# Attention and routed experts on one core: values in two visits, keys in a ring, diagonal masks on VectorE

### Which function is being tuned?

```python
qkv = layernorm(x) @ W_qkv
attn = einsum('bhqd,bhkd->bhqk', q, k) * scale + alibi_bias      # -inf above the diagonal
attn = softmax(attn, axis=-1)
out = einsum('bhqk,bhkd->bhqd', attn, v)
x = x + out @ W_out
x = x + experts(layernorm(x))                                    # top 8 of 64, plus a shared expert
```

### Which lines change?

The masks of the tiles on the diagonal are no longer added by products on TensorE, but by VectorE, in one instruction with the maximum. The value products of a full-width step come in two visits of 256 columns, the first behind the first pair of scores of the next step, the second behind its second pair; the third and fourth tile of a step now stand together ahead of the second pair. Keys lie in a ring of 11 chunks instead of two sets of 8, each chunk with its own position rows loaded, and the queries share the space that the expert weights take later. x is loaded by GpSimd's queue and added at another place in GpSimd's program.

```diff
-            keys = sb(before_weights, "keys", [P, 2, 2, T], F32R)
+            keys = sb(before_weights, "keys", [P, K_KEPT, 2, QB], F32R)
...
-                last = nc.tensor.matmul(into[:, 0:QB - hidden], queries[rows, u % QUERIES_KEPT, l, n * P:(n + 1) * P],
-                                        keys[rows, u % 2, l, key_slot(u, r) * QB + hidden:(key_slot(u, r) + 1) * QB],
-                                        start=True, stop=True)
-                if r == 0:
-                    for c in range(2):
-                        last = nc.tensor.matmul(into[:, c * HALF:(c + 1) * HALF], masks[half:half + HALF, c, :],
-                                                eye[half:half + HALF, :], start=False, stop=True, skip_group_check=True)
-                return last
+                return nc.tensor.matmul(into[:, 0:QB - hidden], queries[rows, u % QUERIES_KEPT, l, n * P:(n + 1) * P],
+                                        keys[rows, (chunks_before[u] + r) % K_KEPT, l, hidden:QB], start=True, stop=True)
...
-            def mix_step(u, i):
+            def mix_columns(u, i, first, end):
+
+                k = step_key(i)
+                at = (chunks_before[u] + k // TB) % V_KEPT
+                for j in range(HJ):
+                    last = nc.tensor.matmul(mix[VW * j:VW * (j + 1), first:end], vals[:, at, k % TB, VW * j:VW * (j + 1)],
+                                            probs[:, i % PROBS, j, first:end], start=(i == 0),
+                                            stop=(i == n_steps(u) - 1), skip_group_check=True)
+                return last
+
+            def mix_in_two(i):
+
+                return i > 0 and step_width(i) == QB
...
                     score_pair(u, i, 0)
-                    for tile in parts[2]:
+                    step_before = (u, i - 1) if i else (u - 1, n_steps(u - 1) - 1)
+                    if step_before[0] >= 0 and mix_in_two(step_before[1]):
+                        start_mix(*step_before)
+                    for tile in parts[2] + parts[3]:
                         score_tile(*tile)
                     score_pair(u, i, 1)
-                    for tile in parts[3]:
-                        score_tile(*tile)
-                    if i:
-                        mix_step(u, i - 1)
-                    elif u:
-                        mix_step(u - 1, n_steps(u - 1) - 1)
+                    if step_before[0] >= 0:
+                        end_mix(*step_before)
...
+            def diagonal_max(n, j, scores):
+
+                width = QB - n * P
+                return nc.vector.tensor_tensor_reduce(scores, scores, diagonal[:, 0:width], 1.0, LOWEST,
+                                                      ALU.add, ALU.max, maxima[:, n, j:j + 1, 0])
+
             def max_tile(v, t):
                 r, n, j, hidden = mixed_tile_of(t)
                 dve.wait_ge(tile_filled, tile_place(v, t) + 1)
+                if r == 0:
+                    diagonal_max(n, j, tile_bank(v, t)[:, 0:QB - hidden]).then_inc(tiles_maxed, 1)
+                    return
```

More of the change, by code:

```diff
@@ L60 @@
 MASKED = -1e30
+LOWEST = -3e38
 E, TOPK, GROUPS, TOPG = 64, 8, 8, 4
@@ L113, in constants @@
         q_rows[n] = -part[:, None]
-    k_rows = np.zeros((PARTS + MAX_ROWS, HJ, T), np.float32)
-    k_rows[0:PARTS] = np.arange(T)
+    k_rows = np.zeros((PARTS + MAX_ROWS, HJ, K_KEPT * QB), np.float32)
+    k_rows[0:PARTS, :, 0:T] = np.arange(T)
     for n in range(MAX_ROWS):
@@ L119, in constants @@
     lowest = round_bf16(np.float32(MASKED))
-    masks = np.zeros((P, 4, P), np.float32)
+    masks = np.zeros((P, 2, P), np.float32)
     for c in range(2):
         row = p[:, None] % HALF + c * HALF
-        masks[:, c] = np.where(row < p[None, :], lowest, 0)
-        masks[:, 2 + c] = np.where(p[None, :] < row, lowest, 0)
+        masks[:, c] = np.where(p[None, :] < row, lowest, 0)
+    diagonal = np.where(np.arange(QB)[None, :] < p[:, None], np.float32(MASKED), np.float32(0))
     tri = np.tile((np.arange(GROUPS)[None, :] < np.arange(GROUPS)[:, None]).reshape(1, -1), (P, 1))
@@ L130, in constants @@
         "c_masks": bf16_bits(masks),
+        "c_diagonal": diagonal.astype(np.float32),
         "c_eye": bf16_bits((p[:, None] % HALF == np.arange(HALF)[None, :]).astype(np.float32)),
@@ L285, in pair_users @@
     return users
[L288 to L297, removed]
 QUERIES_KEPT = 4
@@ L302 @@
 PROBS = 4
+K_KEPT = 11
 def build(nc, x, w_qkv, w_out, gate_w, e_bias, w_packed, s_gate, s_up, s_down,
-          c_q_rows, c_k_rows, c_ident, c_masks, c_eye, c_before, c_tri, c_slot, c_ids, c_spare,
+          c_q_rows, c_k_rows, c_ident, c_masks, c_diagonal, c_eye, c_before, c_tri, c_slot, c_ids, c_spare,
           out):
@@ L315, in build @@
     q_rows_d = dram("q_rows", [PARTS, H, QB], F32)
-    k_rows_d = dram("k_rows", [PARTS + MAX_ROWS, HJ, T], F32)
+    k_rows_d = dram("k_rows", [PARTS + MAX_ROWS, HJ, K_KEPT * QB], F32)
     v_d = dram("v_padded", [T, H * VW], F32)
@@ L335, in build @@
         with ExitStack() as before_weights:
-            keys = sb(before_weights, "keys", [P, 2, 2, T], F32R)
+            keys = sb(before_weights, "keys", [P, K_KEPT, 2, QB], F32R)
             probs = sb(before_weights, "probs", [P, PROBS, HJ, QB])
+            queries = sb(before_weights, "queries", [P, QUERIES_KEPT, 2, QB], F32R)
         weights = sb(kernel_scope, "weights", [P, W_KEPT, W_ROW])
@@ L348, in build @@
             with ExitStack() as scope:
-                attend_and_route(nc, scope, sb, sem, x, w_out, e_bias, q_rows_d, k_rows_d, c_masks, c_eye, c_before,
+                attend_and_route(nc, scope, sb, sem, x, w_out, e_bias, q_rows_d, k_rows_d, c_masks, c_diagonal, c_eye, c_before,
                                  c_tri, c_slot, c_ids, c_spare, qk_d, v_d, slots_d, acc_d,
-                                 pair, ring, mix, ident, g_t, sg_t, su_t, sd_t, keys, probs, weights, w_in, w_packed)
+                                 pair, ring, mix, ident, g_t, sg_t, su_t, sd_t, keys, probs, queries, weights, w_in, w_packed)
         with ExitStack() as scope:
@@ L371, in project @@
 def project(nc, scope, sb, sem, x, w_qkv, gate_w, s_gate, s_up, s_down, c_ident, c_q_rows, c_k_rows,
-            q_rows_d, k_rows_d, qk_d, v_d, pair, single, mix, misc, ident, g_t, sg_t, su_t, sd_t):
+                        q_rows_d, k_rows_d, qk_d, v_d, pair, single, mix, misc, ident, g_t, sg_t, su_t, sd_t):
     MC = 2 * D // P
@@ L608, in _, with attend_and_route @@
             blocks(dve, body)
-def attend_and_route(nc, scope, sb, sem, x, w_out, e_bias, q_rows_d, k_rows_d, c_masks, c_eye, c_before, c_tri,
+def attend_and_route(nc, scope, sb, sem, x, w_out, e_bias, q_rows_d, k_rows_d, c_masks, c_diagonal, c_eye, c_before, c_tri,
                      c_slot, c_ids, c_spare, qk_d, v_d, slots_d, acc_d, pair, ring, mix, ident, g_t, sg_t, su_t, sd_t,
-                     keys, probs, weights, w_in, w_packed):
-    queries = sb(scope, "queries", [P, QUERIES_KEPT, 2, QB], F32R)
-    masks = sb(scope, "masks", [P, 4, P], BF16)
+                     keys, probs, queries, weights, w_in, w_packed):
+    masks = sb(scope, "masks", [P, 2, P], BF16)
+    diagonal = sb(scope, "diagonal", [P, QB])
     eye = sb(scope, "eye", [P, HALF], BF16)
@@ L684, in attend_and_route @@
     kept = sb(scope, "kept", [P, TB, E])
-    place_e = sb(scope, "place", [P, TB, E])
-    place_k = sb(scope, "place_k", [P, TB, E])
+    place_e, place_k = e_logit1, allowed0
     slot8 = sb(scope, "slot8", [P, TB, TOPK])
@@ L689, in attend_and_route @@
     index8 = sb(scope, "index8", [P, TB, TOPK], I32)
-    k_in = [[sem(scope, f"k_in{n}_{c}") for c in range(NB)] for n in range(2)]
+    k_in = [sem(scope, f"k_in{n}") for n in range(K_KEPT)]
     v_in = [sem(scope, f"v_in{n}") for n in range(V_KEPT)]
     q_in = [sem(scope, f"q_in{n}") for n in range(QUERIES_KEPT)]
-    rows_in = [sem(scope, f"rows_in{n}") for n in range(2)]
+    rows_in = sem(scope, "rows_in")
     masks_in = sem(scope, "masks_in")
+    diagonal_in = sem(scope, "diagonal_in")
     consts_in = sem(scope, "consts_in")
@@ L726, in attend_and_route @@
     Q_LOADS = 2 * (len(Q_PART) + 1)
-    K_LOADS = 2 * len(K_PART)
+    K_LOADS = 2 * (len(K_PART) + 1)
     CHAIN = 2
@@ L732, in attend_and_route @@
     chunks_before = [before(n_chunks, u) for u in range(UNITS + 1)]
+    chunks = [(u, r) for u in range(UNITS) for r in range(n_chunks(u))]
     users = pair_users()
@@ L795, in _ @@
             sp.dma_start(eye[:], c_eye.bitcast(BF16)).then_inc(masks_in, 16)
+            sp.dma_start(diagonal[:], c_diagonal).then_inc(diagonal_in, 16)
             q_rows = qk_d[:, 0:D].rearrange("s (g l a d) t -> s g a d l t", g=HG, l=2, a=2)
@@ L798, in _ @@
             q_slopes = q_rows_d.rearrange("s (g l a) t -> g a s l t", g=HG, l=2, a=2)
-            k_consts = k_rows_d.rearrange("s (l a) t -> a s l t", l=2, a=2)
+            k_places = k_rows_d[0:PARTS].rearrange("s (l a) t -> a s l t", l=2, a=2)
```

(128 more changed lines are left out.)

### Where does the old version spend its time?

The page is one execution under the profiler, slowest core; times in us unless marked ns, Lnnn a source line. Parts: engine busy times, 40 slices in busy tenths (PEclk is TensorE's granted clock), DMA queues, the critical chain, the costliest instruction groups (busy, mean ns, idle before and its releaser), DMA issues. The chain is left out here.

```text
span 2436.8 us, 37559 instructions
## 1 busy us (share of the span) xinstructions
PE 2130.8 (87%) x13854; PEld 1091.7 (45%) x13854; DVE 1666.9 (68%) x3388; ACT 1267.5 (52%) x1640; POOL 594.3 (24%) x579
## 2 busy tenths in 40 slices
PE   7858999999999999999999999999998885287880
PEld 4524344344444444444444444444444454266660
DVE  4578988887888888888788878777765645122221
ACT  2202766776666666666666666665564542032230
POOL 2400010112000032000400041024032236567772
PEclk9955999999999999999999998998998977699995
DMA  6872344445222242222322132222221206199987
GB/s 217 307 150 65 121 132 129 126 136 161 67 55 62 56 119 85 62 61 57 101 64 60 52 93 63 52 62 75 54 77 45 76 14 228 56 203 228 185 149 232
DMA packets 213820, 264.30 MB, mean 108 GB/s; under 512 B 37562, under 2 KB 138596, under 8 KB 213544
## 3 DMA queue, kind: packets, MB, share of 16 engines
q1 hardware_dynamic: 173672, 202.34, 29.3%
q0 software_dynamic: 38288, 54.87, 9.8%
q10 hardware_dynamic: 1680, 4.72, 0.5%
HBM read 174.98 MB, written 119.47 MB: 121 GB/s over the span
## 5 line engine op out<-in xcount | busy, mean ns | idle before, releaser
L1248 DVE TENSOR_REDUCE maxima<-ring 128x1 f32<-128x512 f32 (+3 forms) x2176 | 1279.2, 638 | 341.8 <-PE ring L918 178.3
L1111 ACT ACTIVATE probs<-pair 128x1024 f32<-128x1024 f32 (+3 forms) x1152 | 1043.6, 952 | 364.4 <-PE pair L947 286.1
L918 PE MATMUL ring<-keys,queries 50*128 50x512 f32 (+3 forms) x2176 | 775.2, 465 | 53.2 <-DVE maxima L1248 28.2
L918 PEld LDWEIGHTS ring<-keys,queries 50*128 50x128 f32 x2176 | 324.8, 189 | 661.4 <-DVE maxima L1248 511.6
L971 PE MATMUL mix<-probs,vals 128*32 128x512 f32 (+3 forms) x4608 | 586.0, 581 | 0.0
L947 PE MATMUL pair<-queries,keys 58*128 58x512 f32 (+3 forms) x2304 | 561.9, 429 | 18.0 <-ACT gate_up L1152 9.5
L947 PEld LDWEIGHTS pair<-queries,keys 58*128 58x128 f32 x2304 | 295.7, 191 | 106.4 <-issue 33.2
L1237 POOL DMA_INDIRECT slots<-rows,index x256 | 251.2, 981 | 156.7 <-DVE index L1451 79.9
L1223 POOL TENSOR_TENSOR total_in<-total,chosen 128x64 f32<-128x64 f32 x8 | 2.8, 353 | 972.4 <-DVE chosen L1414 972.4
L1641 POOL DMA_INDIRECT acc<-ye,slot_n x128 | 197.5, 1543 | 86.5 <-ACT ye L1599 54.7
L971 PEld LDWEIGHTS mix<-probs,vals 128*32 128x32 f32 x4608 | 91.4, 108 | 129.1 <-issue 106.7
(11 more groups left out here) (153 smaller groups left out, 1523.7 us busy)
## 6 DMA issues: line engine op xcount, KB each, us to landing
keys<-qk_parts SPq DMA_DIRECT2D x864, 64.0 KB, 2.4
vals<-v_padded SPq DMA_DIRECT2D x144, 256.0 KB, 2.9
weights<-in_experts SPq DMA_DIRECT2D x64, 384.0 KB, 6.7
slots<-empty POOLq DMA_DIRECT2D x64, 324.0 KB, 2.9
slot_n<-slots SPq DMA_DIRECT2D x64, 324.0 KB, 3.7
qk_parts<-parts SPq DMA_DIRECT2D x32, 512.0 KB, 2.9
queries<-qk_parts SPq DMA_DIRECT2D x192, 64.0 KB
v_padded<-vpad SPq DMA_DIRECT2D x8, 1024.0 KB, 5.0
```

Source lines behind the costliest of these rows:

```text
L918: last = nc.tensor.matmul(into[:, 0:QB - hidden], queries[rows, u % QUERIES_KEPT, l, n * P:(n + 1) * P], keys[rows, u % 2, l, key_slot(u, ...
L1111: nc.scalar.activation(probs[:, i % PROBS, 2 * l:2 * l + 2, 0:n], pair_of(("scores", u, i, l))[:, :, 0:n], ACT.Exp).then_inc(pair_taken, 1)
L1248: nc.vector.tensor_reduce(maxima[:, n, j:j + 1, r], tile_bank(v, t)[:, 0:QB - hidden], AX.X, ALU.max).then_inc(tiles_maxed, 1)
```

### How fast was the old version?

| | |
|---|---|
| median of 3 runs | 2437.07 us (2427.11 to 2439.99) |
| the profiled execution | 2438.54 us, span 2436.8 us |
| TensorE busy | 2130.8 us (87%) |
| VectorE busy | 1666.9 us (68%) |
| ScalarE busy | 1267.5 us (52%) |
| GpSimd busy | 594.3 us (24%) |

### Faster or slower?

Faster: a run takes 3.1% less time than it did.

The kernel takes 2354.5 us after the change (median of 4 runs, 2352.96 to 2365.52), against 2433.48 us before (4 runs, 2427.11 to 2439.99): a ratio of 0.9685 with a 95% interval of 0.9644 to 0.9727. The profiled execution took 2354.43 us, with a span of 2352.7 us. The first load of the expert weights, which waits for the last value product of the attention, starts at 1939.9 us in the trace after and at 2029.5 us in the trace before. So the attention and what lies ahead of it became 89.6 us shorter, and the rest 5.5 us longer (412.8 against 407.3 us).

The account below looks back on a forecast made before the run. The prediction took TensorE to bound the stretch where the change acts, until VectorE becomes the limit. Its terms summed as 2437 - 60 - 70 + 45 = 2352 us; allowing for losses it said 2370 us, range 2285 to 2440 us.

Parts of the forecast that it names:

- the order (70 less 45): TensorE's full-width steps: about 70 us saved by neighbouring third and fourth tiles, about 45 us lost by splitting the value products.
- losses as VectorE and ScalarE become tight: Some of the summed gain would be lost on these two engines, so 2370 us was said instead of 2352.
- the bare sum of 2352 us: Whole kernel: 2437 - 60 - 70 + 45 = 2352 us, before any allowance for tight engines.
- Some of the mask products overlap, so I count about 60 us: TensorE: 992 mask products removed, 109.0 us busy, some overlapping neighbouring products, so about 60 us saved.
- The fused operation costs 100 ns more: VectorE: fused add and maximum in 496 of 2176 reductions, 100 ns more each, about 50 us, fitting its slack.
- The third and fourth tile side by side save 70 us: TensorE: neighbouring tiles save 0.1 to 0.2 us in each of roughly 450 full-width steps, about 70 us.
- The second visit costs 45 us: TensorE: value products (1.06 us in one visit) split in halves; second start costs 0.1 us per full-width step, about 45 us.
- The key ring and GpSimd's x lie off the path: Key ring, extra key loads and x on GpSimd were given no effect on the time.
- The way to the other side: First half visit stands too close behind its scores; exponentials (0.95 us) stall TensorE in order: 2480 us; chance of slower 0.17.

### Why was the prediction right in its sum and wrong in its terms?

The forecast was 2370 us, in a range of 2285 to 2440 us, with 0.70 on faster. The time is 2354.5 us. The direction and the size came out, but by terms that miss one by one, so the sum is luck: 60 us were forecast for the masks and 11 measured, 25 for the order (70 less 45) and 30 measured, nothing for the rest and 39.5 measured, and 18 us were added for losses as VectorE and ScalarE become tight, while the time came out near the bare sum of 2352 us.

**The main cause.** The gain of some 80 us has three parts, as they come when one after another is put back. The first is the order of TensorE: with the old order put back and all else new, the kernel took 2384.9 us, so the order gives 30 us. The second, and largest, is what the forecast gave nothing: with masks and order both put back, so that only the key ring and x's new place remained, it took 2396.4 us against 2435.9 us before, 39.5 us. The third is the masks, 11 us under the old order. The order's part is shown with the masks on VectorE only: with the mask products on TensorE the kernel took 2405.1 us with the new order and 2396.4 us with the old one.

**"Some of the mask products overlap, so I count about 60 us."** The step that failed is the size. Moving the masks alone, under the old order, gave 11.4 us. The busy time of TensorE fell by only 37.7 us, not 109, which fits products that ran beside others; VectorE gained 25.6 us of work, and TensorE's tile products waited 29.2 us for it instead of 14.9 (250 to 1900 us). With the new order the difference measured was 50 us, but all four runs with the mask products had a lower granted clock (0.918 to 0.928 against 0.929 to 0.936), and in the traced one TensorE ran at half clock for 37 us on end, so the value there stays open.

**"The fused operation costs 100 ns more."** In the kernel with masks on VectorE and the old order, from 600 to 1200 us, the fused instruction took 702 ns at a width of 512 and its separate read-out 141 ns, against 683 ns for the plain reduction. They overlap, since the read-out starts before the first has ended, and over 496 tiles in the ring (and 16 at the start) VectorE's busy time rose by 25.6 us, 50 ns each, where 50 us were forecast. The page "VectorE: DVE Perf Modes" of the Trainium skill, section "Two Vector instructions with no wait between them", says that an operation that also writes out its accumulator is two instructions. This trace agrees, with 128 read-outs of 141 ns on average for 128 fused operations in these 600 us.

**"The third and fourth tile side by side save 70 us."** Wrong in sign where it was measured, with the value products in one visit: with the tiles side by side the kernel took 2430.7 us, 45.7 us more than with the lone tiles (2384.9 us). Lone tiles with two visits were not tried. The estimate added up TensorE's durations, as if nobody else had to keep up. But the tiles go into three banks that VectorE empties at about 0.62 to 0.68 us each. Four of them bunched ahead of a visit of 1.06 us make TensorE wait for a bank (0.32 us in one step) and then VectorE wait for a tile (0.45 us). Between 250 and 1900 us the tile products waited 102.6 us for VectorE in all, against 29.2 us with the lone tiles.

**"The second visit costs 45 us."** Also wrong in sign. The split alone, from 2430.7 to 2354.5 us, gives 76 us. TensorE's busy time in the value products did rise, by 91 us (586.0 before, 676.9 us after), twice the term, for which no row was given. But a visit of 0.64 us after each two tiles spaces them as VectorE takes them: it does 270 us of work in 300 instead of 251 with one visit, and the tile products wait 23.2 us for it instead of 102.6. The two halves of the new order belong together: one costs 46 us, the other gives back 76 us. That they come to 30 us together, near the 25 us of the forecast's two terms, is chance.

**"The key ring and GpSimd's x lie off the path."** Wrong by 39.5 us. x's new place alone, with the sum behind 16 of the 32 scatters, gave 20 us: before, GpSimd's program added x behind the 32 scatters of the block before, and VectorE, in order, waited for that sum (14.3 us in all in the trace before) and let the tiles stand. The ring alone gave 8.5 us, most of it at the start, where TensorE waited 16.6 us for the first keys instead of 23.1. In the last block too TensorE stood 8.15 us before, as it seems for keys that were issued late; there the ring pays only once x is in its new place, since otherwise a wait of 14.3 us for x takes its room (the block took 63.4 us before, 63.1 with the ring alone, 57.9 with x alone, 46.6 with both). All but the first of these waits lie in the late blocks, where a share of busy time over the long ones (87% of VectorE, 98% of TensorE) doesn't show them.

A part of these 39.5 us is clock, of which the forecast says nothing: with ring and x new the mean granted clock was 0.935 to 0.941 in four runs, against 0.922 to 0.933 in 13 runs of the kernel before. In the two traces TensorE spent 44 us of the attention from 250 us on at its lower level, instead of 96. At that level a visit of the value products took 1.93 instead of 1.06 us, so an estimate from these numbers is that the 52 us are worth at most 23 of the 34.5 us between these two executions. What part the waits have by themselves was not separated.

**The way to the other side**, TensorE stalled in order by exponentials that are not ready, did not come. In the new kernel, weight loads of the value products waited 92.6 us for ScalarE between 200 and 1930 us, at most 0.6 us at a time, but the products themselves only 0.4 us in all: what ran ahead of them covered it.

### What carries over to other kernels?

Where one engine makes tiles and another empties a small ring of banks, place the work that makes no tiles between them so that tiles come at the pace at which they are taken: the kernel with the least busy time on TensorE of those with masks on VectorE (2056.5 us, tiles side by side and one visit) was the slowest of these, at 2430.7 us. An instruction on an idle engine can lie on the path by its place in that engine's order: look, in each stage, for a wait on it, not at its share of busy time, and count with the wait the stretch at a lower clock that may follow it (in the kernel before, 12 us at half clock behind a wait of 4.4 us of TensorE). And before a change of several parts is summed, ask of each pair whether one of them hides or uncovers the other's wait.

### What did the runs show of the hardware?

In the kernel with the masks put back on TensorE, the granted clock was 1.00 from 1660 to 1670 us, with TensorE busy 9.17 of 10 us, then 0.53 and 0.50 in the two stretches after, with TensorE busy 9.91 and 10.00 of 10 us: its lower level (1.2 GHz) in the midst of dense work. The longest wait of TensorE in the 5 us before 1670 us was 0.44 us. The page "TensorE: Matmul & The Clock Gate" of the Trainium skill, section "Part 1: The HAM clock gate", says that activity releases the throttle; this stretch doesn't agree with that alone, and what set it off is open.
